# A ScalarE copy of the projected features between TensorE and the normalising product

## The edit

ScalarE copies each half of `pY` to a new SBUF tile `y_feat`, after both squares of the chunk. The multiply into `T` reads `y_feat` and waits for the copy of its half. The next chunk's projection into `pY` waits for that copy, and no longer for the multiply.

```diff
+        y_feat = sb("y_feat", [E, 2, 512])
...
                     for h in range(2):
 
                         if later(2 * n + h - 1):
-                            pe.wait_ge(t_ready, 2 * n + h - 1)
+                            pe.wait_ge(yf_ready, 2 * n + h - 1)
                         mm(pY[:, h, :], bias_lhs[D * h:D * (h + 1), :], bias_rhs[D * h:D * (h + 1), :],
                            start=True, stop=False)
...
                             nc.scalar.activation(sq[:, h, :], pY[:, h, :], ACT.Square).then_inc(sq_ready, 1)
+                        for h in range(2):
+                            if later(2 * n + h - 1):
+                                act.wait_ge(t_ready, 2 * n + h - 1)
+                            copy(y_feat[:, h, :], pY[:, h, :]).then_inc(yf_ready, 1)
...
                         dve.wait_ge(z_full, 8 * t + 2 * c + h - 7)
+                    dve.wait_ge(yf_ready, 2 * n + h + 1)
                     V.tensor_tensor(T[:, GC * c + h:GC * (c + 1):2, :, 0:P],
-                                    pY[:, h, :].rearrange("e (k j p) -> e k j p", j=J, p=P),
+                                    y_feat[:, h, :].rearrange("e (k j p) -> e k j p", j=J, p=P),
                                     rstd2[:, h, :].rearrange("e (k j) -> e k j", j=J).unsqueeze(3)
                                     .to_broadcast([E, 4, J, P]), ALU.mult).then_inc(t_ready, 1)
```

More of the change, by code:

```diff
@@ L218, in build @@
         sq_ready = sem("sq_ready")
+        yf_ready = sem("yf_ready")
         ssq_ready = sem("ssq_ready")
```

## The program it belongs to

```python
e = jnp.stack([tbl_0[ids[:, 0]], ..., tbl_25[ids[:, 25]]], axis=1)   # (2048, 26, 64)
x = layer_norm(dense_t @ Wd.T, gd, bd)                               # (B, 128)
y = layer_norm(jnp.einsum('bnd,ed->bne', e, Ws), gs, bs)             # per feature, 128 wide
y = jnp.einsum('bne,pn->bep', y, Wsi)                                # 26 -> 32 mixed features
y = layer_norm(y, gsi, bsi)                                          # over the 32
y = jnp.swapaxes(y, 1, 2)
T = jnp.concatenate([x[:, None, :], y], axis=1)
Z = jnp.einsum('bnd,bmd->bnm', T, T)
out = layer_norm(Z[:, TRIL_I, TRIL_J] @ Wl.T, gl, bl)                # first 384 columns kept
h = jnp.concatenate([z, r_dense_t], axis=1)
h = jnp.maximum(h @ W_top1 + b_top1, 0.0)
h = jnp.maximum(h @ W_top2 + b_top2, 0.0)
return h @ W_top3
```

## Where the time went without the edit

| | |
|---|---|
| median of three runs | 631.6 us |
| the profiled execution's own time | 633.99 us |
| its span in the trace | 632.3 us |
| PE (TensorE matmul) busy | 522.8 us, 83% |
| PEld (weight load) busy | 414.2 us, 66% |
| POOL (GpSimd) busy | 400.9 us, 63% |
| DVE (VectorE) busy | 370.8 us, 59% |
| ACT (ScalarE) busy | 283.9 us, 45% |
| chain that ended last, by engine | POOL 59%, issue 20%, PE 11%, DMA 7%, ACT 2%, DVE 1% |

### Its profile

The page is one execution under the profiler, slowest core; times in us unless marked ns, Lnnn a source line. Parts: engine busy times, 40 slices in busy tenths (PEclk is TensorE's granted clock), DMA queues, the critical chain, the costliest instruction groups (busy, mean ns, idle before and its releaser), DMA issues.

```text
span 632.3 us, 17060 instructions
## 1 busy us (share of the span) xinstructions
PE 522.8 (83%) x6867; PEld 414.2 (66%) x6867; DVE 370.8 (59%) x845; ACT 283.9 (45%) x774; POOL 400.9 (63%) x425
## 2 busy tenths in 40 slices
PE   3767653849589989979899959997999699999877
PEld 3764542638377877767587738785778577867665
DVE  5533391745738676738486826684577647774510
ACT  0511141434536555535466525554455446555422
POOL 6777777777777777777777777777777774000000
PEclk9857775878879999979899969998999899999999
DMA  6716173483756778666758673869386936463310
GB/s 187 224 27 133 28 145 33 91 141 44 160 59 134 106 133 110 140 79 132 102 114 119 137 97 46 181 82 160 45 174 63 186 46 145 58 155 61 41 35 2
DMA packets 146955, 65.66 MB, mean 104 GB/s; under 512 B 131309, under 2 KB 132333, under 8 KB 146877
## 3 DMA queue, kind: packets, MB, share of 16 engines
q1 hardware_dynamic: 133566, 50.92, 40.9%
q0 software_dynamic: 13312, 13.66, 16.6%
HBM read 41.99 MB, written 22.55 MB: 102 GB/s over the span
## 4 chain that ended last, share of the span: by engine, by line
POOL 59%; issue 20%; PE 11%; DMA 7%; ACT 2%; DVE 1%; SPq 0%; ACTq 0%; DVEq 0%
POOL e_sb L406 59%; PE pW L627 3%; DMA z_dram<-zs 3%; DMA zb<-z_dram 2%; DMA e_sb<-tbl,idx_all 1%; PE pY L581 1%; PE pM L562 1%; PE pA L664 1%; PE pZ L497 1%; PE pA L522 1%; PE pA L700 1%; DMA idx_all<-ids 1%; PE pA L535 1%; PE pA L601 0%; PE pY L575 0%
## 5 line engine op out<-in xcount | busy, mean ns | idle before, releaser
L406 POOL DMA_INDIRECT e_sb<-tbl,idx_all x416 | 399.9, 961 | 129.1 <-issue 126.4
L1229 DVE TENSOR_REDUCE ssq<-sq 128x16 f32<-128x512 f32 x128 | 81.9, 681 | 52.9 <-ACT sq L926 51.0
L926 ACT ACTIVATE sq<-pY 128x512 f32<-128x512 f32 x128 | 69.5, 595 | 53.0 <-PE pY L581 53.0
L1242 DVE TENSOR_TENSOR T<-pY,rstd 128x512 f32<-128x512 f32 x128 | 88.5, 692 | 4.4
L522 PE MATMUL pA<-ident,e_sb 128*128 128x128 f32 x208 | 38.4, 335 | 56.6 <-DMA e_sb<-tbl,idx_all 56.6
L562 PE MATMUL pM<-mixw,en_sb 104*128 104x128 f32 x512 | 75.0, 293 | 2.7 <-DMA en_sb<-e_dram 2.7
L562 PEld LDWEIGHTS pM<-mixw,en_sb 104*128 104x128 f32 x512 | 68.5, 204 | 12.4 <-issue 7.5
L522 PEld LDWEIGHTS pA<-ident,e_sb 128*128 128x128 f32 x208 | 30.7, 174 | 64.3 <-DMA e_sb<-tbl,idx_all 60.9
L497 PE MATMUL pZ<-T 128*32 128x34 f32 x4096 | 60.2, 201 | 14.2 <-DVE T L1242 14.0
L581 PE MATMUL pY<-m_sb,lhs 64*128 64x256 f32 x512 | 70.7, 391 | 0.0
L497 PEld LDWEIGHTS pZ<-T 128*32 128x32 f32 x4096 | 45.7, 112 | 37.6 <-DVE T L1242 20.3
(11 more groups left out here) (162 smaller groups left out, 673.4 us busy)
## 6 DMA issues: line engine op xcount, KB each, us to landing
e_dram<-es_sb SPq DMA_DIRECT2D x32, 416.0 KB
en_sb<-e_dram SPq DMA_DIRECT2D x32, 416.0 KB
z_dram<-zs SPq DMA_DIRECT2D x32, 272.0 KB
zb<-z_dram SPq DMA_DIRECT2D x16, 544.0 KB
e_sb<-tbl,idx_all POOLq DMA_INDIRECT x416, 2.5
dt_all<-dT SPq DMA_DIRECT2D x2, 1024.0 KB, 5.3
wl<-WlT SPq DMA_DIRECT2D x1, 1024.0 KB
w<-W SPq DMA_DIRECT2D x2, 512.0 KB
```

The costliest lines, as they stand in the source:

```text
L406: pool.indirect_dma_start(out=e_sb[v][:, n * D:(n + 1) * D], out_offset=None, in_=tables[n], in_offset=bass.IndirectOffsetOnAxis(ap=idx_al ...
L926: nc.scalar.activation(sq[:, h, :], pY[:, h, :], ACT.Square).then_inc(sq_ready, 1)
L1229: V.tensor_reduce(ssq[:, h, :], sq[:, h, :].rearrange("e (b p) -> e b p", p=P), X, ALU.add)\
L1242: V.tensor_tensor(T[:, GC * c + h:GC * (c + 1):2, :, 0:P], pY[:, h, :].rearrange("e (k j p) -> e k j p", j=J, p=P), rstd2[:, h, :].rearran ...
```

## Expected

Gathers bound the kernel up to 504 us; from there, about 128 us, TensorE is nearly always busy. Terms 3.0 + 1.0 + 0.5 - 0.2 = 4.3 us gave 635.9 us, range 632 to 641 us.

## On the chip

The edit cost 1.9% of the run time.

The changed kernel takes 643.15 us, the median of four runs (641.23 to 645.17); the kernel before takes 631.31 us, also in four (629.14 to 632.62). The ratio is 1.0192, with a 95% interval of 1.0148 to 1.0235: slower by 11.8 us in the medians. The profiled execution of the changed kernel is the quickest of its four (641.23 us, span 639.3 us) and that of the kernel before is slower than all of its four timed runs (633.99 us, span 632.3 us), so the two traces differ by only 7.0 us. What follows accounts for those 7.0 us and not for the whole 11.8 us.

A forecast was written before the change was run, and what follows sets the result against it.

The forecast's parts named there:

- the stretch up to 504 us: Gathers set the pace, TensorE idle 56.6 us in ten waits; added work is swallowed while below that slack in each tile.
- The multiply stays near its 0.69 us: VectorE's multiply into T, now reading SBUF, was expected to stay near its 0.69 us.
- The copies and the later multiplies, 4.3 us: Behind 504 us: two ScalarE copies per chunk, about 1.1 us, delay both multiplies; net 4.3 us with the removed wait.
- three first chunks behind 504 us: First chunks of tiles in the last stretch: TensorE waits about 1.0 us longer in each of three, 3.0 us.
- the third chunks: Last stretch: the later multiply also delays the compaction ahead of the pair transposes, 0.5 us on each of two, 1.0 us.
- the last one: Last chunk of tile 15, which feeds the final round trip through DRAM: 0.5 us.
- the projection's wait that the change removes: Projection's wait for the multiply: 2.5 us in two places, next to nothing behind 504 us; 0.2 us taken off.
- The first chunk of each tile, 1.0 us: Multiply about 1.1 us later, followed by the product TensorE already awaits by 0.21 us; about 1.0 us each in three.

## Review

### Why the prediction was wrong

The prediction was 635.9 us, with a range of 632 to 641 us; measured were 643.15 us. The direction was right, the range was too low, and the largest cause was not in the sum.

**The step that failed: the stretch up to 504 us.** I read correctly that the gathers pace the kernel there and that TensorE waits for them (56.6 us in ten waits), and concluded that what the change adds is swallowed by that slack. This holds only for work that leaves the gathers alone. The change gave VectorE's multiply a second input in SBUF, and such a multiply, when it is running as a gather starts, holds that gather until it is done: 33 of the 39 gathers that were met so took over 1.0 us in place of 0.945 us, and 1 of 46 before. The gathers' busy time grew from 399.9 to 408.5 us, and the last stretch, from the last such wait of TensorE to the end, began at 510.49 us in place of 504.20 us. That is the main cause of the measured outcome: with the multiply reading the squares in SBUF in place of the features in PSUM, and no copy, the kernel took 646.7 us beside 633.52 us for the kernel before. The copies cannot be the main cause: with them and the later multiplies alone, the operand back in PSUM, it took 638.61 us beside the same 633.52 us. The trace of the kernel before had the sign of it: its one product of two SBUF tensors in the steady state, the scaling of the gathered rows into `es_sb`, lengthened 10 of the 11 gathers that it met.

**"The multiply stays near its 0.69 us."** Right (696 ns), and the wrong question. The prediction looked for the price of the operand's place on VectorE alone; it was paid by GpSimd.

**The copies and the later multiplies, 4.3 us.** The prediction counted 3.0 us for three first chunks behind 504 us, 1.0 us for the third chunks and 0.5 us for the last one, and took off 0.2 us for the projection's wait that the change removes. As a cost by itself the sum was about right: the copies with the operand in PSUM cost 5.1 us (ratio 1.0077, interval 1.0038 to 1.0115). In that trace 3.2 us lay in the last stretch, where I had put them, and 1.9 us came from gathers that another two-input instruction held. In the changed kernel the last stretch grew by only 0.7 us. Up to the final store of the pair products it was 1.9 us longer than before (604.92 - 510.49 = 94.4 us against 596.75 - 504.20 = 92.6 us). In it TensorE waited 1.4 us more for `ege` and 0.7 us more for the multiply, together 2.1 us in place of 3.0 us. It waited 0.1 us more for the compaction, in place of 1.0 us, and 0.9 us more for ScalarE's copy to `y_sb`, for which the sum had no term. The removed wait was worth more than 0.2 us: the twelve projections of this stretch took 15.0 us against 15.7 us. The last round trip through DRAM then gave 1.1 us back (11.8 us against 12.9 us from the store to the matmuls that follow the transposes of what came back), which the change does not touch.

In the kernel with the copies and the operand in PSUM, the same distance up to the store was 3.6 us longer than before (602.22 - 506.06 = 96.2 us), 1.7 us more than in the changed kernel. TensorE stood idle as long in both (6.0 and 6.1 us). Its projections, which there still wait for the multiply, took 16.4 us against 15.0 us; four of them took 1.5 to 1.8 us in place of 1.25 us. So the earlier release of `pY` looks worth about 1.4 us once the multiplies are late; it was not tried alone.

**The first chunk of each tile, 1.0 us.** The copies stand ahead of the roots, so the prediction had the multiply, and TensorE's wait behind it, come about 1.1 us later. Right in kind, too large. In the timeline of the changed kernel, the first chunk of tile 14 (start, us, engine, group):

```profile
551.53 1.09 ACT L786 ACTIVATE y_feat<-pY 128x512 f32<-128x512 f32 x2
...
552.65 0.53 ACT L953 ACTIVATE sd<-ssq,eps 128x16 f32<-128x16 f32 x2
...
553.30 0.69 DVE L1249 TENSOR_TENSOR T<-y_feat,rstd 128x512 f32<-128x512 f32 x1
...
554.65 1.38 PE L537 MATMUL pA<-gram,eT 128*128 128x128 f32 x10 [0.86 <-DVE ege L1133]
```

The copies take 1.09 us, as assumed. The multiply comes 553.30 - 550.55 = 2.75 us after the first square, against 545.86 - 543.75 = 2.11 us before. It is 0.64 us later, not 1.1. Before, the first root followed 0.38 us behind the copy to `zs` ahead of it, as it still waited for its sum, and the reciprocal followed 0.48 us behind the root, as VectorE was still at the second sum; now these gaps are 0.17 and 0.37 us. So part of the copies' time went into waits that were there already. TensorE's wait behind it grew by the same amount, from 0.21 to 0.86 us (last row).

### What to carry to other kernels

Before moving an operand between PSUM and SBUF, count the SBUF inputs of the instruction that reads it, and look whether GpSimd works beside it; if GpSimd paces the kernel, a delay of a few tenths of a microsecond in one gather of a dozen (33 of 416 here, 9.0 us in all) goes straight to the time. Slack on the engine that waits protects against more work on that engine, not against a slower pace of the one it waits for. And look in the trace of before for an instruction that already has the form that the change would introduce: what happened to the instructions that ran beside it on other engines is the forecast.

### What the runs showed of the hardware

- A gather on GpSimd that starts while a VectorE multiply with two SBUF inputs runs is held until the multiply ends. It finished 0.81 to 0.83 us after the multiply in each of the 33 gathers lengthened in the changed kernel, and 0.81 to 0.82 us after it in the 43 with the SBUF operand alone. The second input need not be large: `rstd2` gives 16 values in a partition, broadcast to 512.
- A multiply of the same shape with one input in PSUM held a gather in 1 of 46 meetings in the kernel before and in 1 of 42 with the copies kept, and a reduction of one SBUF tensor in none of 45.
- Two SBUF inputs were not the only form that held a gather: four gathers of the changed kernel took 1.02 to 1.09 us, and each ended 0.82 or 0.83 us after one of the short VectorE copies from `zb` to `cz`, which read one SBUF tensor.
- The gather pays, the multiply hardly: the multiply's mean rose from 692 to 696 ns, the gather's from 961 to 982 ns. By the Trainium skill ("SBUF — State Buffer", section "Who interferes with whom"), issue order decides who blocks. The trace agrees for the gather: one that starts second is held, and a multiply that starts 0.28 us into a gather leaves it at 0.94 us. It does not agree for the multiply: in the changed kernel the 87 multiplies that started 0.02 us or more into a gather took at most 696 ns each. Only multiplies that started between 0.04 us before and 0.02 us after a gather's start were held themselves, up to 757 ns there.
- The place of the operand made no difference to the multiply itself: 692 ns with the operand in PSUM, 694 and 696 ns with it in SBUF.
